# An S4 convolution, a mixture and a LoRA FFN on one core: convolution kernels made in two halves of heads, their phase products on ScalarE, gate and up weights loaded by pairs

**Profiler page.** The page is one execution under the profiler, slowest core; times in us unless marked ns, Lnnn a source line. Parts: engine busy times, 40 slices in busy tenths (PEclk is TensorE's granted clock), DMA queues, the critical chain, the costliest instruction groups (busy, mean ns, idle before and its releaser), DMA issues.

```text
span 1248.4 us, 15415 instructions
## 1 busy us (share of the span) xinstructions
PE 1181.8 (95%) x5664; PEld 989.4 (79%) x5664; DVE 932.3 (75%) x1475; ACT 505.7 (41%) x873; POOL 211.9 (17%) x221
## 2 busy tenths in 40 slices
PE   0779999999989999999999999999999999999998
PEld 0678888887878887888888788878887888888886
DVE  8776665765789999938777896587779938777876
ACT  1322222332644546535333463543335525343443
POOL 5034337200000006400000271000005500000000
PEclk9889999999989999999999999999999999999999
DMA  8667786864266679622333786033338731333663
GB/s 288 199 199 245 239 261 227 279 212 152 69 235 217 204 238 348 214 102 76 93 102 101 244 277 205 19 93 100 101 118 300 240 127 49 88 101 95 209 230 133
DMA packets 120109, 219.41 MB, mean 176 GB/s; under 512 B 11233, under 2 KB 61537, under 8 KB 114274
## 3 DMA queue, kind: packets, MB, share of 16 engines
q1 hardware_dynamic: 114658, 210.02, 51.8%
q0 software_dynamic: 5376, 8.40, 2.1%
HBM read 172.08 MB, written 46.30 MB: 175 GB/s over the span
## 4 chain that ended last, share of the span: by engine, by line
PE 81%; DVE 12%; ACT 2%; DMA 2%; issue 2%; SPq 0%; DVEq 0%
PE bank_d L1554 19%; PE bank_c L1554 19%; PE bank_a L1554 17%; PE bank_b L1554 10%; PE ps_base L1554 7%; PE ps_conv L1554 4%; DVE z_r L1031 1%; PE ps_ag L1596 1%; DMA xa<-in_x_t 1%; ACT z_r L759 1%; DVE act_r L1031 1%; DVE u L1475 1%; DVE ph_t L1081 1%; PE ps_ag L1598 0%; DVE act L1401 0%
## 5 line engine op out<-in xcount | busy, mean ns | idle before, releaser
L1554 PE MATMUL bank_d<-z_r,w_r 128*128 128x512 f32 x672 | 163.9, 393 | 3.6 <-DVE u L1475 3.6
L1554 PE MATMUL bank_c<-z_r,w_r 128*128 128x512 f32 x672 | 161.9, 390 | 3.3 <-DVE u L1455 3.3
L1554 PE MATMUL bank_a<-z_r,w_r 128*128 128x512 f32 x672 | 161.5, 389 | 0.0
L717 POOL DMA_INDIRECT low_raw<-in_lora_a,ia_u x96 | 96.7, 1008 | 331.4 <-DVE bg_r L1031 303.0
L1554 PEld LDWEIGHTS bank_d<-z_r,w_r 128*128 128x128 f32 x672 | 127.7, 190 | 30.7 <-issue 4.0
L1554 PEld LDWEIGHTS bank_c<-z_r,w_r 128*128 128x128 f32 x672 | 125.8, 188 | 31.2 <-issue 5.3
L1554 PEld LDWEIGHTS bank_a<-z_r,w_r 128*128 128x128 f32 x672 | 125.9, 188 | 25.9
L1031 DVE TENSOR_TENSOR w_r<-w_r 128x512 fp32r<-128x512 f32 x196 | 131.0, 685 | 0.5 <-ACT w_r L759 0.4
L759 ACT ACTIVATE act_r<-act 128x512 fp32r<-128x512 f32 x140 | 88.2, 631 | 83.6 <-PE bank_c L1554 25.5
L1031 DVE TENSOR_TENSOR act_r<-act,act_r 128x512 fp32r<-128x512 f32 x140 | 97.4, 698 | 20.7 <-ACT act_r L759 20.4
L759 ACT ACTIVATE w_r<-w_r 128x512 fp32r<-128x512 f32 x196 | 110.9, 620 | 4.7 <-DMA w_r<-gate_up_scratch 4.7
(11 more groups left out here) (248 smaller groups left out, 1928.6 us busy)
## 6 DMA issues: line engine op xcount, KB each, us to landing
w_r<-gate_up_scratch SPq DMA_DIRECT2D x84, 512.0 KB, 3.7
wdn<-down_split_scratch SPq DMA_DIRECT2D x28, 1024.0 KB, 5.7
wdn<-down_split_scratch SPq DMA_DIRECT2D x28, 768.0 KB, 5.5
toep<-kernel_scratch SPq DMA_DIRECT2D x32, 512.0 KB, 4.3
xa<-in_x_t SPq DMA_DIRECT2D x8, 1024.0 KB, 9.5
x_scratch<-x1t SPq DMA_DIRECT2D x8, 1024.0 KB, 6.8
res<-x_scratch SPq DMA_DIRECT2D x8, 1024.0 KB, 5.6
out_x<-res SPq DMA_DIRECT2D x8, 1024.0 KB, 5.0
```

What stands on the lines that cost most here:

```text
L717: pool.indirect_dma_start(dst, None, t["lora_a"], bass.IndirectOffsetOnAxis(ap=ia_u[:, sample:sample + 1], axis=0)).then_inc(a_in[u % 2] i ...
L1554: last = pe.matmul(out, wk[a], xk[b], start=start and n == 0, stop=stop and n == total - 1, skip_group_check=more)
```

**Old kernel.**

| | before |
|---|---|
| time, median of 3 runs | 1247.06 us (1245.96 to 1247.89) |
| the profiled execution: its own time, its span | 1250.22 us, 1248.4 us |
| TensorE, VectorE, ScalarE, GpSimd busy | 95%, 75%, 41%, 17% of the span |
| theta parts made, the phases begin | 8.4 us |
| last multiplication of the factors ends | 39.5 us |
| low part of the first 16 kernels ends | 44.6 us |
| first, second half in PSUM | 43.2, 46.9 us |
| first Toeplitz load issued, first convolution starts | 47.0, 53.4 us |
| scales packed | 56.5 us |
| first masked output begins | 57.8 us |

**Computes.**

```python
def _get_kernel(log_dt, C, log_A_real, A_imag, length):      # H 32 heads, N 64 states, 512 steps
    Cc = C[..., 0] + 1j * C[..., 1]
    dt = jnp.exp(log_dt)
    A = -jnp.exp(log_A_real) + 1j * A_imag
    dtA = A * dt[:, None]
    P = dtA[:, :, None] * jnp.arange(length, dtype=jnp.float32)
    Cs = Cc * (jnp.exp(dtA) - 1.0) / A
    return 2.0 * jnp.einsum('hn,hnl->hl', Cs, jnp.exp(P)).real
...
y = causal convolution of masked x with the kernel of its head, plus x * D, masked
# block 0: x = x + base(y) + mixture of 8 rank-16 experts, weighed by a softmax of y less a threshold
# block 1: base and LoRA projection, then
w_eff = w * (su @ sv)                                        # gate, up and down, su @ sv of rank 4
d = silu(x @ gate_eff.T) * (x @ up_eff.T)                    # 512 -> 1792
x = x + d @ down_eff.T
```

**Change tried.**

- The phases, factors and kernels are made in two halves of 16 heads. The second half's sines and exponentials come before slot 0 on ScalarE; its coefficients come in slot 6, its factors in slot 7 and its matmuls and splitting in slot 8.
- The products of theta and the tap table leave GpSimd: ScalarE makes them, one instruction for each head with theta as its scale, except the low products of the first half, which VectorE makes. The decays become one Exp per head. The coefficients of 1/A and the factor decay x sine go to VectorE; GpSimd only clears the zeros.
- ScalarE multiplies the scales by their sign while it makes their high part (VectorE did it in place).
- Gate and up weights are laid out by pairs, each pair with its own semaphore. Four pairs are loaded at the start, the fifth after slot 9, the last two after slot 11; the second half's tiles lie where they go.
- The row indices of the adapters are made in slot 3 instead of before slot 0.

```diff
 
+G_SLOT, F_SLOT, K_SLOT = 6, 7, 8
 
-        gu = [place(n, [P, KD, HID], F32, o) for n, o in (("gate_w", 0), ("up_w", 28672))]
         ps_th = pa.enter_context(nc.psum_tensor("ps_th", [P, HB * P], F32))
         pa.close()
...
             sp.dma_start(ib_i[:], t["adapter_rows"]).then_inc(s_b1, 16)
             sp.dma_start(rowid[:], t["rank_rows"]).then_inc(s_b1, 16)
 
-            for pr in range(PAIRS):
-                cols = slice(2 * P * pr, 2 * P * (pr + 1))
+            def load_gate_up(pr):
                 for m, name in enumerate(("gate_wt", "up_wt")):
-                    sp.dma_start(gu[m][:, :, cols], t[name].rearrange("(k p) i -> p k i", p=P)[:, :, cols]
-                                 ).then_inc(s_big, 16)
+                    sp.dma_start(gu[m][:, pr], t[name].rearrange("(k p) (r i) -> p r k i", p=P, r=PAIRS)[:, pr]
+                                 ).then_inc(s_big[pr], 16)
+
+            for pr in range(FIRST_PAIRS):
+                load_gate_up(pr)
 
             sp.wait_ge(s_kz, 1)
             sp.dma_start(k_d[:, :, 0:P - 1], zeros[:, :, 0:P - 1]).then_inc(s_kout, 16)
-                    sp.dma_start(dst, k_r[:, part, j * SEQ // 2:(j + 1) * SEQ // 2, :].bitcast(F32)
-                                 ).then_inc(s_kout, 16)
+                    sp.dma_start(dst, k_r[j][:, part].bitcast(F32)).then_inc(s_kout, 16)
...
             load_toep(0)
             load_toep(1)
-            store_kernels(1)
             sp.wait_ge(s_tsp, 1)
             for b in range(1, XSLOTS):
                 load_x(b)
...
                 if s < SEQ - 2:
-                    if s == SEQ // 2 - 2:
-                        sp.wait_ge(s_kout, 80)
                     sp.wait_ge(conv_done, s + 1)
                     load_toep(s + 2)
+                if s == K_SLOT + 1:
+                    store_kernels(1)
+                    sp.wait_ge(s_k, 2)
+                    load_gate_up(FIRST_PAIRS)
+                if s == K_SLOT + 3:
+                    for pr in range(FIRST_PAIRS + 1, PAIRS):
+                        if pr == PAIRS - 1:
+                            sp.wait_ge(s_kout, 80)
+                        load_gate_up(pr)
...
-            pool.wait_ge(s_par, 48)
-            pool.wait_ge(s_th, 1)
-
-            def times(v, n0, n1, h0=0, h1=SEQ):
-                return (v[:, h0:h1].unsqueeze(2).to_broadcast([P, h1 - h0, n1 - n0]),
-                        mult[:, n0:n1].unsqueeze(1).to_broadcast([P, h1 - h0, n1 - n0]), ALU.mult)
-
-            for q in range(SEQ // HQ):
-                h0, h1 = q * HQ, (q + 1) * HQ
-                pool.tensor_tensor(ph_h[:, h0:h1], *times(theta_h[:].bitcast(F32), 0, NPH, h0, h1)).then_inc(s_prod, 1)
-                pool.tensor_tensor(ph_l[:, h0:h1], *times(theta_l, 0, NPH, h0, h1)).then_inc(s_prod, 1)
-            pool.tensor_tensor(decay[:, :, 0:LA], *times(rho, PH_S, PH_S + LA))
-            pool.tensor_tensor(decay[:, :, LA:NDEC], *times(rho, PH_Q, NPH)).then_inc(s_decp, 1)
...
-            pool.wait_ge(s_dec, 1)
-            pool.wait_ge(s_sin, SEQ // HQ)
-            pool.tensor_tensor(decay[:, :, LA:NDEC], decay[:, :, LA:NDEC], trig[:, :, PH_Q:NPH], ALU.mult
-                               ).then_inc(s_fac, 1)
             pool.memset(zeros[:], 0.0).then_inc(s_kz, 1)
...
-            for q in range(SEQ // HQ):
+            def products(src, out, q):
+
+                for h in range(q * HQ, (q + 1) * HQ):
+                    last = act.activation(out[:, h], mult[:], ACT.Copy, scale=src[:, h:h + 1])
+                last.then_inc(s_prod, 1)
+
+            def decays(q):
+                for h in range(HQ):
+                    hh = q * HQ + h
+                    last = act.activation(decay[q][:, h], mult[:, PH_C:NPH], ACT.Exp, scale=rho[:, hh:hh + 1])
+                last.then_inc(s_dec, 1)
+
+            def sines(q):
                 act.wait_ge(s_red, q + 1)
                 hs = slice(q * HQ, (q + 1) * HQ)
                 for n0, n1, bias in ((PH_S, PH_C, 0.0), (PH_C, PH_Q, offs[:, 4:5]), (PH_Q, NPH, offs[:, 3:4])):
-                    last = act.activation(trig[:, hs, n0:n1], ph_t[:, hs, n0:n1], ACT.Sin,
+                    last = act.activation(trig[q][:, :, n0:n1], ph_t[:, hs, n0:n1], ACT.Sin,
                                           bias=bias, scale=2 * math.pi)
                 last.then_inc(s_sin, 1)
-            act.wait_ge(s_decp, 1)
-            act.activation(decay[:], decay[:], ACT.Exp).then_inc(s_dec, 1)
+
+            def kernel_high(j):
+                act.wait_ge(s_k, j + 1)
+                high(k_r[j][:, 0], ps_k[j][0:LA, :].rearrange("a (h c) -> a h c", c=LC)).then_inc(s_kh, 1)
+
+            act.wait_ge(s_th, 1)
+            products(theta_h[:].bitcast(F32), ph_h, 0)
+            decays(0)
+            sines(0)
+            products(theta_h[:].bitcast(F32), ph_h, 1)
+            products(theta_l, ph_l, 1)
             act.wait_ge(s_scl, 16)
-            high(scales_h[:], scales_raw[:]).then_inc(s_thi, 1)
+            act.wait_ge(s_cst, 16 * 7)
+            act.activation(scales_h[:, 0:SHORT], scales_raw[:, 0:SHORT], ACT.Copy, scale=pick[:, 1:2])
+            act.activation(scales_h[:, SHORT:SC_ALL], scales_raw[:, SHORT:SC_ALL], ACT.Copy, scale=pick[:, 3:4]
+                           ).then_inc(s_thi, 1)
             act.wait_ge(s_w0, 48)
             high(ag_r[:, :, 0], ag_raw[:])
             high(moeb_r[:, 0], moeb_raw[:]).then_inc(s_whi, 1)
-
-            for j in range(2):
-                act.wait_ge(s_k, j + 1)
-                high(k_r[:, 0, j * SEQ // 2:(j + 1) * SEQ // 2, :],
-                     ps_k[j][0:LA, :].rearrange("a (h c) -> a h c", c=LC)).then_inc(s_kh, 1)
...
             u_high(0)
+            u_high(1)
+            kernel_high(0)
+            sines(1)
+            decays(1)
             for s in range(SEQ + 1):
-                if s + 1 < SEQ:
+                if 0 < s < SEQ - 1:
                     u_high(s + 1)
...
+                if s == K_SLOT:
+                    kernel_high(1)
                 if s == 0:
-                    act.wait_ge(s_kout, 80)
+                    act.wait_ge(s_sin, 2)
                     high(base_r[:, 0], base_raw[:]).then_inc(s_whi, 1)
...
-            for q in range(SEQ // HQ):
+            def phases_begun(q):
+
+                hs = slice(q * HQ, (q + 1) * HQ)
+                T = ph_t[:, hs]
+                step(dve.tensor_tensor(T, turns[:, hs].unsqueeze(2).to_broadcast([P, HQ, NPH]),
+                                       mult[:].unsqueeze(1).to_broadcast([P, HQ, NPH]), ALU.mult))
+                for n0, n1, off, _, _ in PHASES:
+                    last = dve.tensor_scalar(T[:, :, n0:n1], T[:, :, n0:n1], off, MAGIC, ALU.add, ALU.add)
+                step(last)
+
+            def phases_reduced(q):
                 hs = slice(q * HQ, (q + 1) * HQ)
                 T, H, L = ph_t[:, hs], ph_h[:, hs], ph_l[:, hs]
-                groups = ((PH_S, PH_C, 0.0, -HALF_TURN, HALF_TURN),
-                          (PH_C, PH_Q, 0.25, -HALF_TURN - 0.25, HALF_TURN - 0.25),
-                          (PH_Q, NPH, offs[:, 0:1], offs[:, 1:2], offs[:, 2:3]))
-                step(dve.tensor_tensor(T, turns[:, hs].unsqueeze(2).to_broadcast([P, HQ, NPH]),
-                                       mult[:].unsqueeze(1).to_broadcast([P, HQ, NPH]), ALU.mult))
-                for n0, n1, off, _, _ in groups:
-                    last = dve.tensor_scalar(T[:, :, n0:n1], T[:, :, n0:n1], off, MAGIC, ALU.add, ALU.add)
-                step(last)
                 if q == 0:
-
-                    AE, AI2 = (cw[:, n, :] for n in (5, 6))
-                    dve.scalar_tensor_tensor(AE, ea, 0.5, ea, ALU.mult, ALU.mult)
-                    step(dve.scalar_tensor_tensor(AI2, ai, 0.5, ai, ALU.mult, ALU.mult))
-                    step(dve.tensor_tensor(AE, AE, AI2, ALU.add))
-                    dve.reciprocal(INV2, AE).then_inc(s_inv, 1)
+                    step(dve.tensor_tensor(L, theta_l[:, hs].unsqueeze(2).to_broadcast([P, HQ, NPH]),
+                                           mult[:].unsqueeze(1).to_broadcast([P, HQ, NPH]), ALU.mult))
                 dve.wait_ge(s_prod, 2 * q + 1)
                 step(dve.scalar_tensor_tensor(T, T, -MAGIC, H, ALU.add, ALU.subtract))
-                dve.wait_ge(s_prod, 2 * q + 2)
                 step(dve.tensor_tensor(T, L, T, ALU.subtract))
-                for n0, n1, _, least, most in groups:
+                for n0, n1, _, least, most in PHASES:
                     last = dve.tensor_scalar(T[:, :, n0:n1], T[:, :, n0:n1], least, most, ALU.max, ALU.min)
                 last.then_inc(s_red, 1)
 
+            def gains():
+
+                CR, CA, CB, CC, CD, AE, AI2 = (cw[:, n, :] for n in range(7))
+                ci = pack[:, 4, :]
+                dve.scalar_tensor_tensor(AE, ea, 0.5, ea, ALU.mult, ALU.mult)
+                dve.scalar_tensor_tensor(AI2, ai, 0.5, ai, ALU.mult, ALU.mult)
+                dve.tensor_tensor(CA, ci, ai, ALU.mult)
```

(169 more changed lines are left out.)

40 lines of the change are left out of this document (removed).

**Predicted.** TensorE waits for the convolution kernels in the first 90 us, then bounds the kernel. 10 - 2.5 - 1.3 - 0.5 = 5.7 us, raised to 7 us for an idle stretch perhaps shrinking: 1240 us, range 1233 to 1246.

**Effect.** Change in run time: -0.21%.

| | before | after |
|---|---|---|
| time, median of 20 runs each | 1247.97 us (1245.89 to 1250.89) | 1245.72 us (1242.19 to 1247.67) |
| ratio of the times | | 0.9979 (0.9972 to 0.9986) |
| span of the profiled execution | 1248.4 us | 1242.7 us |
| first half of the kernels split | 44.6 us | 34.2 us |
| first convolution starts | 53.4 us | 40.5 us |

The change made the kernel 0.21% faster by the ratio, 2.2 us by the medians, where 7 us were forecast. The two spans differ by 5.7 us, since the profiled executions fell on different sides of their medians: that of before took 1250.22 us, that of after 1244.55 us. The single traces therefore show where time goes, and the medians how much it is.

What follows compares the result with a forecast made beforehand.

Steps and rivals of the forecast that it cites:

- half a microsecond for late pairs of weights: Subtracted in the sum: late loading of gate and up weight pairs would give back 0.5 us.
- strongest way to the other side: Toeplitz loads held in the in-order DMA queue, ScalarE late: slots 8 to 12 stall 3 us each, 1253 us; slower 0.07.
- 1.3 us more for the idle stretch before the third convolution: TensorE's idle stretch before convolution 2 perhaps shrinking too, raising the gain from 5.7 to 7 us.
- sum of 5.7 us: Whole kernel: 10 us gained at the start, less 2.5, 1.3 and 0.5 us given back.
- 10 us of gain for the third one: Convolution 2 waits behind x loads that follow the packed scales; these come about 11 us sooner, 10 us taken.
- The timing of ScalarE's per-head work: Start of kernel: ScalarE sets the pace, products to 12.5, exponentials to 17.7, sines to 20.6 us.
- the way from the split kernels to the first convolution: Store and load keep their 8.9 us after the low part near 35.5 us; first convolution near 44.5 us.
- about 10 us back: Start of kernel: time VectorE loses beside GpSimd, three additions of 6.01 us and other stretched operations, about 10 us regained.
- Row indices: Slot 3: making them there gives back about 1.3 us of VectorE.
- The second matmuls: Slot 8: the second half's products with their first matmul give back about 2.5 us of TensorE.
- VectorE's room for the later factors: VectorE can take the later factors: busy 20.53 of 30 us where TensorE is full.

**Why the prediction was only partly right.**

**What the change brought, and the main cause.** The kernel became 0.21% faster (ratio 0.9979, 0.9972 to 0.9986), 2.2 us by the medians; measured again it was 0.31% faster (0.9958 to 0.9979). It starts its steady work 12.6 us sooner: the scales are packed, and the x loads behind them issued, at 43.9 instead of 56.5 us, and the first convolution starts at 40.5 instead of 53.4 us. It kept only part of that, because the last three pairs of gate and up weights, 3 MB, are now loaded in the middle of block 0 beside x loads that TensorE cannot do without. In the traces the lead over the kernel before is 12.6 us in slot 2 (the third head) and 4.0 us in slot 13, and 5.0 us of the difference go in slots 10 to 13. With these late loads alone put into the kernel before, it took 1251.4 us, 3.6 us more by the ratio. With them spread over slots 8, 11 and 15 in the kernel after, it took 1238.8 us, 4.5 us less than the unedited kernel beside it, and nothing was lost in slots 10 to 13.

**The step that failed: "half a microsecond for late pairs of weights".** It is a term of the sum that was sized too small. The prediction asked whether each pair would land before its own slot wanted it. They did. It did not ask what they delay. The x load of slot 9 is issued behind the first pair and behind stores of kernels; it landed 10.1 us after its issue, and ScalarE idled 6.25 us for it, where it idled 2.8 us in the kernel before. Counted from the masked output of slot 9, x was there after 15.4 us instead of 11.8. TensorE then stood still for 1.9 us and ran its next matmuls at a lower granted clock, 0.67. In the trace the term was 5.0 us, ten times the forecast; by the times of whole kernels it was 3.6 us (late pairs put into the kernel before) or 4.5 us (pairs spread), seven to nine times. A second trace of the same kernel lost 2.1 us in those slots, with x as late but with the full clock behind the stall. The prediction's strongest way to the other side named this queue, but with the Toeplitz loads held up and 3 us for each of five slots; what stalled was the x load, and the time went in three slots.

**A term without a ground: 1.3 us more for the idle stretch before the third convolution.** The sum of 5.7 us was raised to 7 because that stretch might shrink too, though its end was already what the 10 us counted. TensorE's idle time there was 4.1 us in the kernel before and 5.3 us in the one after, so it did not shrink.

**The start: right in its mechanism, too small in size.** The forecast had the first convolution at 44.5 us, and 10 us of gain for the third one, since its tile is loaded behind x loads that wait for the packed scales; it was 40.5 us and 12.6 us, the same 12.6 us by which the x loads were issued sooner. The timing of ScalarE's per-head work was close (sines ended at 20.1 us, forecast 20.6; low part at 34.2, forecast 35.5). What was off was the way from the split kernels to the first convolution, taken over as 8.9 us and measured as 6.3 us. The store took 2.5 us both times. In the kernel before, TensorE was then busy with filler transposes up to the convolution at 53.4 us; in the kernel after these ended at 35.6 us, and the convolution followed its Toeplitz tile, which took 3.6 us to land. Fewer weights in the queue do not explain it: with only four pairs loaded at the start, the kernel before had its tile after 3.8 us (5.6 with all of them) and still started its first convolution at 53.8 us, behind the fillers.

**GpSimd beside VectorE: "about 10 us back".** With six multiplications put back on GpSimd, which nobody waits for, the kernel took 1249.7 us. Measured against the kernel before, that is 5.9 us more than the unedited kernel took in the second comparison, and 4.6 us more than in the first. The x loads were issued 5.9 us later. This contention is worth more than the whole measured gain. The prediction's 10 us stood for more operations than that run put back, so it is neither confirmed nor refuted. The Trainium skill, "SBUF — State Buffer", section "Who interferes with whom", says that a VectorE instruction with two SBUF inputs contends with a GpSimd instruction that reads SBUF, and calls the shared port pair an exclusive lock. The trace agrees: 3.01 us for an operation that takes 1.26 us alone, beside a GpSimd operation of 1.90 us.

**Two halves.** With both halves made ahead of slot 0 again and all else as after, the kernel took 1254.0 us, 0.93% or 11.6 us more by the same measure (10.4 us against the first comparison), and more than the kernel before. Its lead over the kernel before in slot 2 was -0.5 us: without the halves, the rest of the change gains nothing at the start. The reason is VectorE's order, in which the second half's factors and splitting stand ahead of the scales; these were packed at 57.1 us, and the x loads and the third convolution followed 13 us later than in the kernel after. The 64 filler transposes, 8.0 us of them, delayed the first convolution in that run, but the third one waited for its tile, which landed no later behind the x loads than in the other kernels. A head at a time, ScalarE's products take 3.95 us for 16 and put ScalarE on the path; with the halves only 32 of the 80 product and decay instructions stand ahead of the first factors, and 16 come after the first kernels are split. The 32 between run while VectorE and TensorE make the first kernels, and hold up the splitting to 33 us. In slot 2 the halves are worth 13.1 us of lead and GpSimd's silence 6.0 us, together more than the 12.6 us gained; they overlap.

**Given back in slots 3 and 8.** Row indices: forecast 1.3 us, measured 1.7 us. The second matmuls: forecast 2.5 us, measured 2.0 us. VectorE's room for the later factors: right, no slot from 4 to 8 lost anything in the trace of the kernel after.

**The sum.** In the trace 12.6 - 1.7 - 2.0 - 5.0 leaves 3.9 us, and 4.3 us is the lead at the end of block 0; the two spans differ by 5.7 us, so 1.4 us more come behind it. The medians show 2.2 us. The trace of the kernel before, the base of every lead, is of an execution 2.3 us above its median, and that of the kernel after of one 1.2 us below its own; one source of such scatter is seen, a second execution of the kernel after that ran slot 5 with a granted clock of 0.50 instead of 1.00 and lost 2.6 us there. Where in the program the scatter of the kernel before arises was not traced, so the 2 us between the lead and the medians stay open.

**What to carry to other kernels.**

When loads are moved off a crowded start into a steady stretch, ask not only whether they land in time but which load is issued behind them and who waits for that one; here the kernel was fastest with one pair to a slot, in slots that issue no x load. Work on an engine nobody waits for can still be dear, if it takes turns with one on the critical path: compare the same instruction with and without company in the trace. When one event is brought forward, look for the other events that gate the same stage: here the packed scales, and not the first convolution, set how early the steady part began. A part that looks neutral, as cutting work into halves, may be what makes the other parts pay.

**What the runs showed of the hardware.**

- VectorE and GpSimd took turns by whole operations, in both directions: 3.01 us for 1.26 us beside 1.90 us, then 2.79 us on GpSimd. Additions with one SBUF input were held up too: two of 288 and 256 elements took 2.09 us instead of 0.51. So were VectorE's smallest instructions, 32 elements wide, in slot 13: 0.75 us instead of 0.19 beside a GpSimd operation of 0.73 us.
- Two executions of one kernel differed by 2.6 us in one slot through the granted clock alone, 0.50 against 1.00, after the same idle 2.44 us of TensorE. After an idle 1.87 us the clock read 0.67 in one of them; in the other it stayed at 1.00 after 1.66 us.
- A load of 1 MB of x in the middle of block 0 took from 7.4 to 12.3 us to land. Behind a pair of weights it took 9.5 us in one trace of a kernel and 10.1 us in another, and 9.5 us without late weights in the kernel before: the time from issue to landing alone did not show the delay; the time of issue has to be read with it.
